# Score stages ordered by token halves, the first mix behind pair 6, and unread matmuls in TensorE's waits

## The edit

The four score stages go by halves of the tokens (both head pairs of the first half, then both of the second) in every sequence; before, only the opening did so. Probabilities of the first half are turned at pair 4 and those of the second at pair 6. The first mix moves from pair 7 to behind pair 6, the second from behind slot -8 to ahead of it, and the tail statistics from phase 0 to phase 2 of slot 6. Unread matmuls are added: 5 more at the very start, 3 ahead of the first queries, 4 in the first scores, 7 more ahead of the first x2, 3 behind it, 5 ahead of the first routing weights, and 7 ahead of the last x2.

```diff
--- before.py
+++ after.py
@@ -57,9 +57,8 @@
     HALF = NB // 2
     HT = TILES // 2
     LAST = NSEQ - 1
-    STAGES = [(hf, gp) for gp in range(HG // 2) for hf in range(2)]
+    STAGES = [(hf, gp) for hf in range(2) for gp in range(HG // 2)]
     NSTAGE = len(STAGES)
-    OPENING_STAGES = [(hf, gp) for hf in range(2) for gp in range(HG // 2)]
     GB, HB = 6, 4
     LAG = 5
     RING = 8
@@ -70,7 +69,7 @@
     TURNS = GU_TURNS + DOWN_TURNS
     FRONT, BACK = 6, 5
     POOL_SETS, DVE_SETS = 10, 3
-    CLOCK_SECOND_AT = {(-8, 2): 3, (-4, 2): 12}
+    CLOCK_SECOND_AT = {(-8, 2): 3, (-4, 2): 19}
     scale = 1.0 / float(np.sqrt(HD))
 
     with ExitStack() as ctx:
@@ -248,17 +247,17 @@
 
 
         SP_AT = dict(x_again=-7, parts=-3, values=(0, 1, 2, 3), values_second=(-6, -5, -4, -3), x=4, keep=7, store=7)
-        PE_AT = dict(values_second=(-6, 2), mix_second=(-8, 2), turn_heads=(-7, 2), project=(-6, 0), turn_xn=(-6, 2), queries_keys=(-5, 1),
+        PE_AT = dict(values_second=(-6, 2), mix_second=(-8, 0), turn_heads=(-7, 2), project=(-6, 0), turn_xn=(-6, 2), queries_keys=(-5, 1),
                      turn_x2=(-3, 0), logits=(-3, 1), values=(-1, 0), turn_route=(-1, 2),
-                     scores=((1, 1), (2, 2), (3, 2), (4, 2)), turn_y=(6, 0), mix_first=(7, 1))
+                     scores=((1, 1), (2, 2), (3, 2), (4, 2)), turn_y=(6, 0), mix_first=(6, 2))
         ACT_AT = dict(values_second=(-5, 0), take_heads=(-7, 1), first_norm=(-7, 2), take_xn=(-6, 2), queries=(-5, 2), second_norm=(-4, 0), keys=(-4, 1),
                       take_x2=(-3, 0), route_exp=(-2, 0), values=(-1, 0), take_route=(-1, 2), take_y=(4, 0),
                       exps=((3, 1), (4, 0), (6, 0), (6, 0)), tail_norm=(7, 2))
         DVE_AT = dict(divide=(-8, 2), first_statistics=(-8, 2), attention_statistics=(-6, 0), add_attention=(-5, 0),
                       route_shift=(-3, 1), route_scores=(-2, 0), find_top=(-2, 0),
                       weigh_experts=(-1, 0), queries_01=(-1, 1), queries_23=(0, 1),
-                      shifts=((1, 1), (2, 2), (3, 2), (5, 0)), queries_01_second=(-5, 2), queries_23_second=(-1, 1), tail_statistics=(6, 0),
-                      probs=((5, 2), (6, 2), (6, 0), (7, 0)))
+                      shifts=((1, 1), (2, 2), (3, 2), (5, 0)), queries_01_second=(-5, 2), queries_23_second=(-1, 1), tail_statistics=(6, 2),
+                      probs=((4, 0), (4, 0), (6, 0), (6, 0)))
         POOL_AT = dict(first_deviations=(-7, 0), attention_deviations=(-7, 2), second_deviations=(-5, 2),
                        low_queries=(-4, 0), low_keys=(-4, 2), zero_experts=(1, 2), tail_deviations=(6, 2),
                        tail_residual=(7, 2))
@@ -829,7 +828,7 @@
                                       ALU.subtract).then_inc(shifted_ready, 1)
 
             def turn_probs(s, u):
-                hf, gp = (OPENING_STAGES if s == 0 else STAGES)[u]
+                hf, gp = STAGES[u]
                 dve.wait_ge(probs_ready, s * NSTAGE + u + 1)
                 dve.transpose(probs_t[:, hf, 2 * gp:2 * gp + 2, :],
                               probs[:, u, :].rearrange("p (g c) -> p g c", g=2)).then_inc(probs_t_ready[hf], 1)
@@ -987,7 +986,7 @@
                         if a is not None:
                             if at == DVE_AT["queries_01_second" if late is None else "queries_01"]:
                                 own_queries(a, 0)
-                            for u in (0, 2, 1, 3):
+                            for u in range(NSTAGE):
                                 if at == DVE_AT["probs"][u]:
                                     turn_probs(a, u)
                             for u in range(NSTAGE):
@@ -1074,7 +1073,7 @@
 
             def scores_in_place(u):
 
-                hf, gp = OPENING_STAGES[u]
+                hf, gp = STAGES[u]
                 banks = score_banks(0, u)
                 if u == 0:
                     pe.wait_ge(band_in, 16)
@@ -1100,6 +1099,7 @@
                     for b in range(HALF):
                         product(i, b, 0, 0)
                 if u == 0:
+                    keep_clock(y_ps[:], 4)
                     pe.wait_ge(q_own_ready, 2 * HPG)
                     pe.wait_ge(k_lo_ready, 1)
                 for i in range(2):
@@ -1251,8 +1251,9 @@
                 pe.transpose(up_even[:, 2 * P:2 * P + EXPERTS], cls_sb[:], ident[0:EXPERTS, 0:EXPERTS]).then_inc(setup_pe, 1)
 
             def opening():
-                keep_clock(y_ps[:], 20)
+                keep_clock(y_ps[:], 25)
                 turn_xn(0)
+                keep_clock(y_ps[:], 3)
                 queries_keys(0)
                 values(0)
                 keep_clock(y_ps[:], 3)
@@ -1285,6 +1286,8 @@
                         e, p = pair_of(slot, late, early)
                         if e is not None and phase == 1:
                             gate_and_up(e, p)
+                        if late is None and b is not None and at == (0, 1):
+                            keep_clock(y_ps[:], 5)
                         if b is not None and at == ((0, 1) if late is None else PE_AT["turn_route"]):
                             turn_route(b, a)
                         if b is not None:
@@ -1295,7 +1298,13 @@
                             if at == PE_AT["project"]:
                                 project_heads(b)
                             if at == PE_AT["turn_x2"]:
+                                if a is None:
+                                    keep_clock(work_a[:], 7)
                                 turn_x2(b)
+                                if late is None:
+                                    pe.wait_ge(turned_hi, TURNS)
+                                    pe.wait_ge(turned_lo, GU_TURNS)
+                                    keep_clock(y_ps[:], 3)
                             if at == PE_AT["logits"]:
                                 logits(b)
                         if late is None and b is not None:
```

## The program it belongs to

```python
x = x + layernorm(attn(layernorm(x)))      # 16 heads of 8, window +-16 tokens
x = x + layernorm(ffn(layernorm(x)))
# attn: q, k, v = x @ W + b; scores / sqrt(8), banded; softmax; times v; @ Wo + bo
# ffn, for each of 2048 tokens:
scores = softmax(x @ cls_w.T)                       # 40 experts, 8 of them "zero" experts
idx = top_k(scores + bias, 6); w = scores[idx] * 2.5
out = x * sum(w of zero experts)
for e in range(32):                                 # routed experts, computed densely
    gate, up = split(x @ Wgu[e].T)                  # 64 each
    out += w[e] * ((silu(gate) * up) @ Wd[e].T)
```

## Where the time went without the edit

| what | value |
|---|---|
| time, median of 3 runs (lowest to highest) | 274.47 us (273.94 to 274.48) |
| the profiled execution's own time | 272.28 us |
| its span in the profile | 270.5 us |
| mean granted TensorE clock | 0.958 |
| TensorE matmul busy | 239.1 us (88%) |
| VectorE busy | 182.3 us (67%) |
| ScalarE busy | 133.4 us (49%) |
| GpSimd busy | 125.4 us (46%) |
| chain that ended last, by engine | PE 44%, DVE 21%, ACT 15%, issue 7%, POOL 6%, DMA 4% |

### Profiler output for the unedited kernel

How to read it: one execution, slowest core, us unless ns; L and a number is a source line. 1 busy time by engine, 2 the same in 40 slices (tenths; PEclk the granted TensorE clock), 3 DMA queues, 4 the chain that set the end, 5 groups by cost and what they waited for, 6 DMA issues and landing times.

```text
span 270.5 us, 6045 instructions
## 1 busy us (share of the span) xinstructions
PE 239.1 (88%) x2289; PEld 161.5 (60%) x2289; DVE 182.3 (67%) x478; ACT 133.4 (49%) x217; POOL 125.4 (46%) x141
## 2 busy tenths in 40 slices
PE   5789979578969999999799999997997999999980
PEld 2355648355647666565567575654674756788860
DVE  6385886889886638996985479969745563443323
ACT  2554537454861587248646774288324642242211
POOL 4340801103732785173467762623737345767522
PEclk9995999989999999999999999999999599999995
DMA  7931853114780603242477132433672004607301
GB/s 153 212 67 27 180 136 93 29 29 148 185 250 9 188 7 93 75 133 66 132 235 231 39 73 64 131 96 88 191 243 83 0 12 167 203 19 256 95 0 40
DMA packets 40127, 30.30 MB, mean 112 GB/s; under 512 B 17786, under 2 KB 31138, under 8 KB 40098
## 3 DMA queue, kind: packets, MB, share of 16 engines
q1 hardware_dynamic: 39522, 29.58, 39.4%
q0 software_dynamic: 144, 0.26, 0.6%
q10 hardware_dynamic: 432, 0.07, 0.3%
HBM read 22.98 MB, written 1.31 MB: 90 GB/s over the span
## 4 chain that ended last, share of the span: by engine, by line
PE 44%; DVE 21%; ACT 15%; issue 7%; POOL 6%; DMA 4%; SPq 3%; POOLq 0%; ACTq 0%; DVEq 0%
PE y_ps L1234 7%; PE gate_ps L1192 4%; PE gate_ps L1194 3%; PE gate_ps L1193 3%; DVE pair_sb L907 3%; DMA heads_out<-in_L_attn_x 3%; ACT L658 3%; SPq L315 3%; ACT pair_sb L658 3%; DVE row_max L823 3%; ACT x L557 3%; PE score_ps L1211 3%; ACT probs L624 2%; PE y_ps L1211 2%; DVE q_own_sb L801 2%
## 5 line engine op out<-in xcount | busy, mean ns | idle before, releaser
L473 POOL TENSOR_TENSOR pair_sb<-pair_sb,route_wide 128x512 f32<-128x512 f32 x64 | 81.5, 1281 | 80.2 <-DMA route_wide<-route_dram 41.4
L658 ACT ACTIVATE pair_sb<-gate_ps 128x512 f32<-128x512 f32 x64 | 38.2, 597 | 74.5 <-PE gate_ps L1194 74.0
L1234 PE MATMUL y_ps<-pair_sb,down_t 128*128 128x512 f32 x96 | 51.6, 620 | 0.0
L1192 PE MATMUL gate_ps<-x_hi,gu_hi 128*128 128x512 f32 x64 | 42.2, 659 | 6.7 <-ACT pair_sb L658 6.6
L907 DVE TENSOR_TENSOR pair_sb<-pair_sb,up_even 128x512 f32<-128x512 f32 x32 | 21.9, 684 | 31.2 <-ACT pair_sb L658 23.1
L907 DVE TENSOR_TENSOR pair_sb<-pair_sb,up_odd 128x512 f32<-128x512 f32 x32 | 21.7, 680 | 18.2 <-PE up_odd L1194 8.8
L1194 PE MATMUL gate_ps<-x_lo,gu_hi 128*128 128x512 f32 x64 | 25.7, 402 | 0.0
L1193 PE MATMUL gate_ps<-x_hi,gu_lo 128*128 128x512 f32 x64 | 25.7, 402 | 0.0
L1192 PEld LDWEIGHTS gate_ps<-x_hi,gu_hi 128*128 128x128 f32 x64 | 12.4, 193 | 21.7 <-ACT pair_sb L658 11.1
L834 DVE STREAM_TRANSPOSE probs_t<-probs 128x1024 f32<-128x1024 f32 x16 | 19.1, 1223 | 2.5 <-ACT probs L624 2.5
L823 DVE TENSOR_REDUCE row_max<-score_ps 128x8 f32<-128x512 f32 x28 | 17.9, 679 | 0.7 <-PE score_ps L1091 0.7
(11 more groups left out here) (219 smaller groups left out, 458.3 us busy)
## 6 DMA issues: line engine op xcount, KB each, us to landing
route_wide<-route_dram SPq DMA_DIRECT2D x128, 128.0 KB, 3.0
qk_parts<-qk_split SPq DMA_DIRECT2D x36, 68.0 KB, 2.0
carry_kept<-carry_kept SPq DMA_DIRECT2D x4, 514.0 KB, 3.9
heads_out<-in_L_attn_x SPq DMA_DIRECT2D x5, 256.0 KB, 3.5
pair_sb<-in_L_ffn_gate_up_proj SPq DMA_DIRECT2D x4, 256.0 KB, 5.0
route_wide<-in_L_ffn_gate_up_proj SPq DMA_DIRECT2D x4, 256.0 KB, 5.0
v_own<-v_rows SPq DMA_DIRECT2D x48, 18.0 KB, 1.9
x_sb<-in_L_attn_x SPq DMA_DIRECT2D x3, 256.0 KB
```

Of the source, the lines that this page charges most:

```text
L473: pool.tensor_tensor(hidden[:, p % HB, :], gated[:, n % GB, :], route_wide[:, n % RING, :], ALU.mult).then_inc(hidden_ready, 1)
L658: act.activation(silu_sb[:, p % 2, :], gate_ps[:], ACT.Silu).then_inc(silu_ready, 1)
L1192: pe.matmul(ps, w_hi, a_hi, start=start, stop=False)
L1234: pe.matmul(y_ps[:], down_t[:, p, :], hidden[:, p % HB, :], start=(p == 0), stop=(p == PAIRS - 1)).then_inc(down_done, 1)
```

## Forecast, written ahead of the run

TensorE was taken to set the pace or be waited for, at half clock in the opening and before the last logits, idle for a silu in three steps. 1.5 + 0.4 + 2.4 + 1.3 = 5.6 us, less 0.5: 269.4 us (266.6 to 273.0).

## Measured

The edit cost 0.85% of the run time.

| what | before | after |
|---|---|---|
| time, median | 274.32 us (14 runs) | 275.69 us (14 runs) |
| ratio after to before | | 1.0085, 95% interval 1.0057 to 1.0114 |
| the profiled execution's own time | 272.28 us | 277.48 us |
| its span | 270.5 us | 275.7 us |

The kernel became slower, by 0.85%, some 2.3 us. The ratio compares the faster executions of each kernel, those within 1.5% of its fastest, and so is larger than the quotient of the two medians over all runs, 1.005. Single executions spread widely: 271.3 to 278.1 us before, 274.4 to 278.7 us after. The two profiles lie near opposite ends of that spread and differ by 5.2 us, so a gap between them isn't yet a gap between the kernels.

What follows compares the result with a forecast made beforehand.

Steps and rivals of the forecast that it cites:

- a little: Each of three steps: later statistics delay the second mix and division a little, routing following close behind; 0.8 us gained per step.
- 0.8 us of gain in each of three steps: Pair 7's gate waits 1.67 us for a silu; an earlier mix of 1.47 us fills that wait; 2.4 us in all.
- The opening's 1.5 us: Opening: two products at full clock give 1.9 us back, the score and softmax chain gains less; counted as 1.5 us.
- the unread matmuls fit into waits that exist already: Opening: the added unread matmuls fit into existing waits; if they keep the clock up, two products give 1.9 us back.
- two query and key products back at full clock: Opening: query matmuls take 1.12 us at full clock, 2.08 at half; the second sequence's keys release loads ahead of x's load.
- the 0.4 us counted for the fill ahead of the first x2: Before the first x2: the fill saves only the logits' loss, some 0.4 us, as VectorE's routing follows.
- 1.3 us from the one ahead of the last logits: Last x2 and logits: at full clock logits start 0.5 us sooner and take about 0.9 us, not 1.76; 1.3 us.
- The side named as strongest against the forecast: New holes: two clock falls, each 3.4 us of work, and mixes' gain lost to later division; about 276 us; slower 0.11.

## Review

### Why the prediction was wrong

The forecast was 269.4 us, 5 us faster; the kernel took 275.69 us against 274.32 and was slower by some 2.3 us, by the ratio of 1.0085.

**The main cause was written off as "a little".** The forecast said that tail statistics moved later would delay the second mix and the division slightly, and counted 0.8 us of gain in each of three steps. The move is what made the kernel slower: with the tail statistics alone put back from phase 2 to phase 0 of slot 6 the kernel took 272.09 us, a ratio of 0.9942, so the move costs 0.0143 of the time, 3.9 us (between 2.3 and 5.6 by the two intervals). It works in two ways that were not followed:

- The residual and the store of the finished sequence wait for the statistics, and the load of the next x stands behind that store in SyncE's queue. With the statistics put back, store and x load go out 1.2 us sooner after the routing before them, and the second step shrinks from 55.71 to 54.88 us from routing to routing.
- In the last step no probabilities are turned, so nothing needed the move. There the tail's norm on ScalarE comes later in the middle of silus that TensorE waits for: 1.45 us of wait in the stretch that TensorE bounds. From the last routing to the end it took 52.2 us, 50.4 with the move undone, and 50.5 in the kernel before.

By the stages of the two profiles this is 0.83 us in the second step, 1.44 in the third (3.01, less 1.57 by which the turning of the last x2 and the routing behind it differed through the clock) and 1.78 at the end, 4.05 us together, beside 3.9 us measured. Only the end is steady: three profiles with the later statistics have 52.1 to 52.2 us there, five with the earlier ones 50.4 to 50.5. The two steps vary by up to 0.8 us from one profile to another.

**The mixes gained what was said, a little smaller.** The step was that a mix ready earlier fills TensorE's wait for the silu behind the exponentials. The wait went: gates waited 3.1 us for silus in all, 6.6 us before, with the 1.45 us above among the 3.1. With the tail statistics back, the three stages from routing to routing took 48.74, 54.88 and 54.32 us. Before they took 49.35 and 55.32, and the third 54.97 in an execution without a fall of the clock there (that of the kernel before with unread matmuls in its opening alone). That is 0.6, 0.4 and 0.65 us, 1.7 us in place of 2.4. No run has the mixes and the score order alone, so this size is read from stages and not measured by itself. With the 3.9 us of the move it leaves the kernel 2.2 us slower, near the 2.3 measured; the unread matmuls then come to about nothing in sum.

**The opening's 1.5 us were not there.** One step was that the unread matmuls fit into waits that exist already. At the very start they did not: TensorE waited 1.21 us there, and with 5 more of them on the kernel before they ran until 10.56 us, past the time when x was ready (9.30). The other step was that two query and key products back at full clock bring the first x load forward. They did run at full clock, 1.13 us in place of 2.08. But in a run without the added matmuls, in which they ran at full clock too, the x load left at 42.72 us, no sooner than at half clock in the kernel before (42.55).

On the kernel before the opening's unread matmuls alone made it 3.1 us slower, at a ratio of 1.0114. The twelve loads of query and key parts stand behind the second half of the weights in SyncE's queue: asked for at 31.93 us and not at 34.38, they took 11.85 us to issue and not 8.13, and the x load left at 43.82 us and not at 42.55, 0.58 us of which came from the late start. TensorE came sooner and waited longer, 4.64 us ahead of the first x2 in place of 2.24, fell to half clock there, and logits took 1.93 us where 1.36 had been; in the changed kernel they took 1.77, so the 0.4 us counted for the fill ahead of the first x2 were not there either.

So SyncE's queue ends the opening. With that one load issued from ScalarE's queue the same opening led to a time of 270.28 us, 6.5 us by ratio under the run with it on SyncE's, and to a first routing at 55.49 us in place of 61.63. The Trainium skill, "DMA: Bandwidth & Descriptors", section "Queues, rings and completion order", says that SyncE and ScalarE each own a queue row of their own with rings on the same 16 engines; the run agrees, in that the load on ScalarE's queue left at 38.22 us while SyncE was still issuing parts.

What the opening's matmuls cost within the whole change is open. Taking out all those added up to the first routing left the time where it was (1.0087 against 1.0085), and taking out the opening's, once the tail statistics were back, gave 0.9905 against 0.9942 with overlapping intervals.

**Two half-clock stretches that were counted on do not come in every execution.** The forecast took 1.5 us from the opening's and 1.3 us from the one ahead of the last logits. In two runs without the added matmuls in the opening the second queries took 1.12 and 1.13 us, at full clock. Ahead of the last logits, from the turning of the last x2 to the routing, the kernel before took 11.08 us with a fall; with unread matmuls in its opening alone, and none here, it took 9.12 without one. With the 7 unread matmuls the clock held in four kernels (9.13 to 9.14 us) and fell in the changed one (10.71). So a fall costs 1.6 to 2.0 us there, and neither its presence before nor its absence after is certain; one profile of each kernel doesn't tell how often the 7 matmuls prevent it. The Trainium skill, "TensorE: Matmul & The Clock Gate", section "What's actually happening", calls the stretch at the lower clock variable from run to run at a kernel's start. The traces agree, in that the same 25 unread matmuls at the start took 6.87 to 8.44 us in five kernels, and they show a like variation in the middle.

The side named as strongest against the forecast, two falls of the clock and the mixes' gain lost to a later division, gave the right time (276 us) by another cause, and by luck: twice 3.4 us and 2.4 us on top of 269.4 add up to 278.6. With the second mix put back behind slot -8 the heads were turned 33.82 us after the routing, and 33.80 in the changed kernel, so a division held up by the earlier mix was not seen. That run's 1.0041 lies under 1.0085 with an overlap, and is left open.

### What to carry to other kernels

When a piece is moved to make room for another, follow its consumers through every queue that works in order: here statistics set a residual, the residual a store, and the store the next load. Move it only in the steps that need the room. Before a wait is filled or a clock held up, measure the wait, and ask what the next one is for; where a queue of loads ends the stage, an engine that comes sooner only waits longer, and here lost its clock there.

### What was not expected of the hardware

Small loads asked for while 256 and 512 KB weight loads were still under way in the same queue were slow to issue: in the changed kernel the first of twelve part loads took 4.97 us to issue and the twelve 12.55, in the kernel before, asked for 3.3 us later, 0.64 and 8.13. That the weight loads are the reason is not shown, since no run moved them. And with the same instructions of TensorE at a place the clock fell in one execution and held in another: in the opening (2.08 and 1.12 us for the second queries) and ahead of the last logits (11.08 and 9.12 us from the last x2 to the routing).
